# Attention kernel on eight cores: order of the opening stage, issuers of the first stack transfers, one PSUM bank, three orders on the transfer queue

### Which function is being tuned?

```python
def _L0_conv_ref(m, ...):            # m = group norm of x, shape (1, 256, 256, 256)
    m_norm = layer_norm(m) * ln_w + ln_b
    q, k, v = (to_heads(m_norm @ w.T) for w in (wq, wk, wv))     # 8 heads of 32
    gate = sigmoid(to_heads(m_norm @ wg.T + bg))
    # q, k, v and gate are multiplied by the mask
    logits = einsum('bihqd,bihkd->bihqk', q, k) / sqrt(32)       # 256 x 256 for each column and head
    logits = where(pair_mask, logits, -1e9)
    o = einsum('bihqk,bihkd->bihqd', softmax(logits), v) * gate
    return o @ wo.T + bo
x = x + _L0_conv_ref(_gn(x), ...)    # _gn: statistics over all rows and columns for each of 32 groups
```

### What was edited?

The k stack of unit 0 of column 0 is issued by ScalarE and not by SyncE, whose q stack of unit 1 follows at once. ScalarE drains k of column 1 before it issues the k stack of unit 3, and issues both k stacks of column 1 ahead of the two drains of g. TensorE runs the second v job ahead of the first sm unit, the first g job after it, and the other three sm units one after another; the second g job goes into job bank 2 (memory of the st buffers), for whose drain the first st unit now waits; the filler is 6 matmuls in place of 8 and 4. VectorE takes the row statistics of pair 1 ahead of the drain of k of column 1. The load of x for pair 3 stands ahead of the q stacks of pair 1. In the loop the last q stack of the next pair is issued ahead of the store of an output. Two pads are dropped and one shortened, so that SBUF tiles lie at other addresses.

```diff
--- before.py
+++ after.py
@@ -49,7 +49,7 @@
 KINDS = ("zt", "q", "k", "v", "g", "out")
 
 FIRST_BANK = {("zt", 0): 0, ("q", 0): 2, ("k", 0): 3, ("zt", 1): 1, ("v", 0): 2, ("q", 1): 0, ("k", 1): 1,
-              ("v", 1): 3, ("g", 0): 0, ("g", 1): 1}
+              ("v", 1): 3, ("g", 0): 0, ("g", 1): 2}
 
 
 def job_bank(kind, number, pair):
@@ -116,11 +116,8 @@
         bv_row = sb("bv_row", [P, HD])
         consts_col = sb("consts_col", [P, 6])
         keep = sb("keep", [P, NQ, I])
-        w_hi = {n: sb(f"w_hi_{n}", [P, NC, HD], F32R) for n in "vo"}
-        w_lo = {n: sb(f"w_lo_{n}", [P, NC, HD], F32R) for n in "vo"}
-        sb("pad_w", [P, 32])
-        w_hi.update({n: sb(f"w_hi_{n}", [P, NC, HD], F32R) for n in "qkg"})
-        w_lo.update({n: sb(f"w_lo_{n}", [P, NC, HD], F32R) for n in "qkg"})
+        w_hi = {n: sb(f"w_hi_{n}", [P, NC, HD], F32R) for n in "qkvgo"}
+        w_lo = {n: sb(f"w_lo_{n}", [P, NC, HD], F32R) for n in "qkvgo"}
         bias = {n: sb(f"bias_{n}", [P, NM]) for n in "qkvg"}
         lnw_col, lnb_col, bg_col = (consts_col[:, 2 * i:2 * i + 2] for i in range(3))
         lnwq_col = sb("lnwq_col", [P, NC])
@@ -139,9 +136,8 @@
 
 
 
-
         stack_at = nc.sbuf_base
-        stack_home = sb("stack_home", [P, 4 * NH * 2 * S + 112])
+        stack_home = sb("stack_home", [P, 4 * NH * 2 * S + 16])
         key_sums = sb("key_sums", [P, NM, 4, S])
         xb = sb("xb", [P, 2, NQ, 2, C])
         zt = [sb("zt_hi", [P, NC, 2 * S], F32R), sb("zt_lo", [P, NC, 2 * S], F32R)]
@@ -418,9 +414,8 @@
             load_x(1)
             sp.wait_ge(s_drained["q"], 1)
             stack_column(sp, "q", 0, 0, s_first_stack[0][0])
+            stack_column(sp, "q", 0, 1, s_first_stack[0][1])
             sp.wait_ge(s_drained["k"], 1)
-            stack_column(sp, "k", 0, 0, s_first_stack[0][0])
-            stack_column(sp, "q", 0, 1, s_first_stack[0][1])
             stack_column(sp, "k", 0, 1, s_first_stack[0][1])
             stack_column(sp, "q", 0, 3, s_first_stack[0][3])
             sp.wait_ge(s_drained["q"], 2)
@@ -435,11 +430,11 @@
                 sp.dma_start(qs[0][SHIFT_ROW + r:SHIFT_ROW + r + 1, :, 0:S].bitcast(F32),
                              shift[NH * r:NH * (r + 1), :].bitcast(F32)).then_inc(s_shift_row, 16)
             load_mask(1, 1)
+            load_x(3)
             stack("q", 1, 1, 0)
             stack("q", 1, 1, 1)
             stack("q", 1, 1, 2)
             stack("q", 1, 1, 3)
-            load_x(3)
 
             def body(pair, half, par, first, left):
                 even, odd = 2 * pair, 2 * pair + 1
@@ -453,10 +448,10 @@
                     stack("q", pair + 1, 1 - par, 2)
                 if left >= 1:
                     stack("k", pair + 1, 1 - par, 3)
+                if left >= 1 and not first:
+                    stack("q", pair + 1, 1 - par, 3)
                 if pair >= 2:
                     store_out(pair - 2, par)
-                if left >= 1 and not first:
-                    stack("q", pair + 1, 1 - par, 3)
                 load_rsum(even, 0)
                 if left >= 4:
                     load_x(pair + 4)
@@ -773,15 +768,16 @@
             drain_hi("k", 0, 0, 0)
             drain_hi("zt", 1, 0, 0)
             act.wait_ge(s_drained["k"], 1)
+            stack_column(act, "k", 0, 0, s_first_stack[0][0])
+            drain_hi("q", 1, 0, 0)
             stack_column(act, "k", 0, 2, s_first_stack[0][2])
-            drain_hi("q", 1, 0, 0)
+            drain_hi("k", 1, 0, 0)
             stack_column(act, "k", 0, 3, s_first_stack[0][3])
-            drain_hi("k", 1, 0, 0)
-            drain_hi("g", 0, 0, 0)
             act.wait_ge(s_drained["k"], 2)
             stack_column(act, "k", 1, 0, s_first_stack[1][0])
+            stack_column(act, "k", 1, 1, s_first_stack[1][1])
+            drain_hi("g", 0, 0, 0)
             drain_hi("g", 1, 0, 0)
-            stack_column(act, "k", 1, 1, s_first_stack[1][1])
             drain_hi("zt", 0, 1, 1)
             drain_hi("zt", 1, 1, 1)
             for i in range(2):
@@ -1036,8 +1032,8 @@
             drain("v", 0, 0, 0)
             drain("q", 1, 0, 0)
             maxes(0, 0)
+            row_statistics(1)
             drain("k", 1, 0, 0)
-            row_statistics(1)
             row_aggregate(1)
             maxes(0, 1)
             maxes(0, 2)
@@ -1386,15 +1382,14 @@
             run_job("v", 0, 0, 0, 0)
             run_job("q", 1, 0, 0, 0)
             run_job("k", 1, 0, 0, 0)
-            keep_warm(8)
+            run_job("v", 1, 0, 0, 0)
             run_sm(0, 0, 0, 0, 0)
-            run_job("v", 1, 0, 0, 0)
+            run_job("g", 0, 0, 0, 0)
             run_sm(0, 0, 0, 0, 1)
-            run_job("g", 0, 0, 0, 0)
             run_sm(0, 0, 0, 0, 2)
+            run_sm(0, 0, 0, 0, 3)
             run_job("g", 1, 0, 0, 0)
-            run_sm(0, 0, 0, 0, 3)
-            keep_warm(4)
+            keep_warm(6)
             run_job("zt", 0, 0, 1, 0)
             run_job("zt", 1, 0, 1, 0)
             keep_warm(18)
@@ -1407,6 +1402,7 @@
                 if first:
 
                     pe.wait_ge(s_drained["v"], 2)
+                    pe.wait_ge(s_drained["g"], 2)
                     run_st(even, 0, par, 0)
                     run_job("k", 0, pair, 1, par)
                 run_sm(odd, 1, half, par, 0)
```

### Where does the old version spend its time?

One profiled execution on the slowest core, in us unless ns is written; L12 is line 12 of the kernel. 1 busy time (PEld: TensorE's weight loads), 2 busy tenths in 40 slices (PEclk: granted clock), 3 DMA queues, 4 the chain that ended last, 5 costly groups with the idle time before them and its releaser, 6 DMA issues.

```text
span 735.6 us, 16471 instructions; the slowest of 8 cores (724.5 to 735.6 us)
## 1 busy us (share of the span) xinstructions
PE 587.3 (80%) x5085; PEld 505.6 (69%) x5085; DVE 554.7 (75%) x1130; ACT 244.1 (33%) x323; POOL 442.4 (60%) x444
## 2 busy tenths in 40 slices
PE   0184556445448888899999999999999999999894
PEld 0184546444448677788878879888888788798674
DVE  4877677777765665797887878878888888788663
ACT  0000121000002333455444545454454455455341
POOL 2131222121114656888889888988888899876653
PEclk9999999999999998999999999999999999999987
DMA  8999999999933683767768668678686687686622
GB/s 274 338 342 332 329 335 336 342 331 339 346 124 83 152 185 109 182 165 206 163 182 212 156 194 203 169 211 198 163 227 159 171 207 176 174 205 148 172 74 79
DMA packets 66922, 156.23 MB, mean 212 GB/s; under 512 B 10515, under 2 KB 19322, under 8 KB 58634
## 3 DMA queue, kind: packets, MB, share of 16 engines
q1 hardware_dynamic: 60134, 151.26, 71.4%
q10 hardware_dynamic: 6416, 3.33, 1.7%
q0 software_dynamic: 288, 0.59, 0.3%
HBM read 93.82 MB, written 10.47 MB: 142 GB/s over the span
## 4 chain that ended last, share of the span: by engine, by line
PE 30%; SPq 25%; DMA 23%; issue 6%; DVE 5%; POOL 5%; ACT 4%; ACTq 0%; DVEq 0%; POOLq 0%
DMA xs<-x_groups 16%; SPq L329 12%; SPq L354 9%; PE psum L1266 9%; PE psum L1328 5%; POOL key_sums L612 4%; PE psum L1305 4%; PE psum L1287 3%; DMA qs<-stage_q 3%; ACT probs L693 3%; PE psum L1277 3%; PE psum L1362 2%; DVE gn_stats L858 2%; PE psum L1344 2%; DMA xb<-x_own 1%
## 5 line engine op out<-in xcount | busy, mean ns | idle before, releaser
L858 DVE BATCH_NORM_STATS2 gn_stats<-xs 128x6 f32<-128x512 f32 x256 | 158.1, 681 | 56.6 <-DMA xs<-x_groups 56.3
L943 DVE TENSOR_REDUCE psum<-psum 128x2 f32<-128x512 f32 x256 | 164.8, 689 | 44.7 <-PE psum L1305 42.6
L612 POOL TENSOR_TENSOR key_sums<-probs 128x1024 f32<-128x1024 f32 x62 | 148.0, 2389 | 37.4 <-ACT probs L693 37.1
L693 ACT ACTIVATE probs<-psum 128x1024 f32<-128x1024 f32 x128 | 131.1, 1025 | 93.8 <-PE psum L1328 93.6
L1180 PE MATMUL psum<-tile_dev,mean_weight 128*128 128x8 f32 x128 | 36.4, 358 | 79.2 <-POOL tile_square L530 79.2
L1328 PE MATMUL psum<-qs,ks 99*128 99x256 f32 x512 | 84.2, 287 | 9.2 <-ACT probs L693 6.1
L1180 PEld LDWEIGHTS psum<-tile_dev,mean_weight 128*128 128x128 f32 x128 | 32.8, 317 | 83.7 <-issue 83.7
L1305 PE MATMUL psum<-ks,qs 97*128 97x256 f32 x512 | 85.7, 287 | 4.3 <-DMA ks<-stage_k 2.5
L528 POOL TENSOR_SCALAR tile_dev<-gn_stats,gn_pilot 128x8 f32<-128x8 f32 x64 | 19.8, 309 | 110.6 <-DVE gn_stats L858 97.4
L1305 PEld LDWEIGHTS psum<-ks,qs 97*128 97x128 f32 x512 | 74.7, 191 | 13.3 <-issue 8.0
L1328 PEld LDWEIGHTS psum<-qs,ks 99*128 99x128 f32 x512 | 70.9, 193 | 12.9 <-issue 12.4
(11 more groups left out here) (182 smaller groups left out, 1353.9 us busy)
## 6 DMA issues: line engine op xcount, KB each, us to landing
xs<-x_groups SPq DMA_DIRECT2D x64, 1024.0 KB, 29.1
qs<-stage_q SPq DMA_DIRECT2D x180, 128.0 KB, 2.7
ks<-stage_k SPq DMA_DIRECT2D x180, 128.0 KB, 2.6
xt<-x_own SPq DMA_DIRECT2D x16, 512.0 KB, 4.5
xb<-x_own SPq DMA_DIRECT2D x16, 512.0 KB, 5.4
rsum_all<-rsum_rows SPq DMA_DIRECT2D x31, 256.0 KB, 3.0
out<-xb SPq DMA_DIRECT2D x15, 512.0 KB, 4.6
rsum_rows<-rsum ACTq DMA_DIRECT2D x31, 64.0 KB, 2.4
```

What stands on the lines that cost most here:

```text
L612: nc.gpsimd.tensor_tensor(key_sums[:, m, :, :], probs[:, m, 0, :, :], probs[:, m, 1, :, :], ALU.add)\
L693: nc.scalar.activation(probs[:, unit // 2, unit % 2, :, :].rearrange("p g q -> p (g q)"), scores.rearrange("p b n -> p (b n)"), ACT.Exp).t ...
L858: last = nc.vector.bn_stats(gn_stats[:, j, n, :], xs[:, j % STAT_BUFFERS, n * STAT_CHUNK:(n + 1) * STAT_CHUNK])
L943: nc.vector.tensor_reduce(neg_max[:, :, unit + 4 * h], sm_psum[:, h, :].rearrange("p (q k) -> p q k", q=NQ), X, ALU.max, negate=True).then ...
```

### How long did it take before?

| what | value |
|---|---|
| median of 3 runs | 734.01 us (731.19 to 734.11) |
| the profiled execution: its own time, its span | 737.19 us, 735.6 us |
| PE, DVE, POOL, ACT busy | 80%, 75%, 60%, 33% |
| the chain that ended last | PE 30%, SPq 25%, DMA 23% |
| issue to landing: xt<-x_own (512 KB) | 4.5 us |
| issue to landing: ks<-stage_k, qs<-stage_q (128 KB) | 2.6 us, 2.7 us |
| issue to landing: out<-xb (512 KB) | 4.6 us |

### Did it help?

Change in run time: -0.4%.

The changed kernel takes 729.71 us (median of 11 runs), the kernel before 732.88 us (median of 11 runs beside it). The ratio is 0.996, with a 95% interval of 0.9945 to 0.9975: faster by 0.4%, some 3 us. The prediction said 729.8 us.

What follows compares the result with a forecast made beforehand. Between 228 and 280 us the path through stack transfers, sm units, maxima and shift binds, not TensorE's own work. Opening 1.7, shift wait 1, clock 1, loop 0.5 sum to 4.2: 734.0 - 4.2 = 729.8 us, range 724.5 to 735.0.

Steps and rivals of the forecast that it cites:

- the opening: Column 0's sm units: unit 1 starts near 241 us, last maxima near 247.5 for 249.46; counted as 1.7 us.
- the loop: ScalarE's 19.0 us wait for the last q stack shrinks; at most 0.6 us a pair, 0.5 us counted in all.
- The forecast's likeliest case: Whole kernel: faster by over 0.5%, chance 0.50, against 0.38 for within 0.5% and 0.12 for slower.
- most of it has other causes: Loop: most of the at most 0.6 us a pair was put down to other causes; 0.5 us counted in all.
- load of pair 3: Column 1's first st unit: 1 us back of its 1.98 us wait for the second shift, plus 1 us of clock.
- which the transposes and q jobs of pair 1 inherit: After the opening: its gain of 1.5 to 2 us passes on to pair 1's transposes and q jobs.
- a clock that might stay up: Stretch of the second shift: clock 0.81 cost about 3.4 us of 18; a third of it, 1 us, counted.
- The prediction's strongest way to a slower time: Opening: back-to-back units idle, the clock drops, first st unit waits for g; 738 us; slower by over 0.5%, chance 0.12.
- The two costs named for this case: Opening, slower case: 3.4 us for a clock dip and 1.5 us of waiting, outweighing an opening gain near zero.

### Why was the prediction right in its sum and wrong in its parts?

The forecast was 729.8 us, 4.2 us faster than 734.01 us. Measured were 729.71 us against 732.88 us for the kernel before beside it, a ratio of 0.996 (0.9945 to 0.9975): 3.2 us faster. That the time agrees to 0.1 us is luck twice over. The kernel before itself measured 1.1 us less than the 734.01 us that the forecast started from. And in the sum one term that was too large (the opening) and one that was too small (the loop) made up for each other in part. The forecast's likeliest case, faster by over 0.5%, did not come; 0.4% did.

**The main cause of the gain is the order in the loop.** With only that order put back, the last q stack of the next pair again issued behind the store of an output, the otherwise changed kernel took 734.47 us, 0.9998 (0.9972 to 1.0024) of the kernel before: no gain is left. The mean span of its eight cores was 0.7 us above that of the kernel before, while with the pads put back instead, on the same chip, it was 2.5 us below. The same edit alone on the kernel before gave 731.94 us, 0.9982 (0.9960 to 1.0003), and a mean span 1.2 us shorter. VectorE transposes the row maxima of each column once; from the fifth to the thirty-first of these, 26 columns, the mean of the cores was 371.2, 371.9, 371.1, 370.9 and 370.2 us in the five kernels with the new order, 371.1 on the mean, and 372.9, 373.6, 372.7, 372.7 and 373.2 us in the five with the old one, 373.0 on the mean: 1.9 us. How the lateness travels is seen in the chain of waits of the kernel before, 430 to 500 us (start, us, what):

```profile
455.67 0.53 SPq L380
...
456.36 0.59 SPq L329
456.95 0.05 issue
457.00 0.97 SPq L329
457.97 0.04 issue
458.01 3.66 DMA qs<-stage_q
...
461.81 0.04 ACT stage_q L675
461.86 0.55 issue
462.40 1.02 ACT probs L693
463.43 0.14 issue
463.56 0.74 PE psum L1328 x4
```

Line 380 is the store of 512 KB. The q stack is three transfers of 128 KB (line 329) behind it; the last starts to be issued at 458.01 and lands 3.66 us later. ScalarE may not drain the next q before it has landed, and ScalarE's program has the next exponentials behind that drain, so these come late and TensorE's next st unit with them. In the changed kernel the stack goes first. SyncE's queue before, and then after, the change:

```profile
453.69 1.88 SPq L329 DMA_DIRECT2D ks<-stage_k  x3
455.67 0.53 SPq L380 DMA_DIRECT2D out<-xb  x1
456.36 2.76 SPq L329 DMA_DIRECT2D qs<-stage_q  x3
```
```profile
445.03 1.84 SPq L325 DMA_DIRECT2D ks<-stage_k  x3
447.02 1.84 SPq L325 DMA_DIRECT2D qs<-stage_q  x3
448.97 0.51 SPq L376 DMA_DIRECT2D out<-xb  x1
```

The q stack now follows the k stack by 0.15 us, where it followed by 0.79. Between 300 and 700 us, on the mean of the pairs of all cores of the two profiles, the q stack landed 5.7 us after the end of the k stack's issue before and 4.6 us after it in the changed kernel. Of these 1.1 us, 0.8 are the time in which SyncE issued the store, 0.2 a quicker issue of the stack itself, and 0.1 a quicker landing. The wait behind the store's bytes is small: the last transfer landed 3.0 us after the start of its issue before and 2.9 us after (medians), so the 3.66 us of the pair shown are not the usual case. The Trainium skill, DMA: Bandwidth & Descriptors, section "Queues, rings and completion order", says that each DMA engine takes the descriptors of a ring in their order; by that a stack issued behind a store has its bytes to wait for, and the traces bear this out by some 0.1 us only. ScalarE's wait for that stack, 5.9 to 19.0 us by core in the kernel before, is at most 2.1 us on any core after.

**The step that failed most was the size of this term.** The prediction saw the wait of 19.0 us in 12 pairs and that TensorE was busy 31.35 of 32 us, and allowed 0.6 us a pair at most, but counted 0.5 us for the whole loop, because "most of it has other causes". TensorE's own list of waits was the better guide: 4.0 us for exponentials in six waits on the slowest core, 2.5 us on the mean of the cores, which fell to 1.2 and 1.3 us in the changed kernel. The profiles give 1.7 us from the fifth to the thirty-first transpose, and the times of the undone edit say 0.38% (0.9998 against 0.996), 2.8 us. With the edit undone that stretch grew by 2.0 us, but the two columns ahead of it shrank by 0.8 us. The difference between 1.2 us in the profiles and 2.8 us in the times is not located; the profiled execution with the loop put back was the fastest of its twelve.

**The edits don't add up, and why is open.** Alone, the mean spans changed by -1.4 us (load of pair 3), +0.8 (opening), -1.2 (loop) and +1.0 us (pads), 0.8 us of gain in all, where the whole change brought 0.4%, some 3 us. Alone, the load's move gave as much as the loop's order. Inside the change the loop's order is worth more than alone, and no run shows what makes it so; the changed kernel with the opening put back was not measured.

**The opening's 1.7 us came by half at the first shift, and was not inherited.** The prediction put the last maxima at 247.5 us for 249.46. From VectorE's first work on zt to its transpose for column 0 (the first shift) the mean of the cores fell by 1.5 us, from 22.9 to 21.4 us. But in the kernel before, the three cores with a low clock there had 24.1 us and the five others 22.1 us, so that an undisturbed core, such as the one that the prediction read, won some 0.8 us. And "which the transposes and q jobs of pair 1 inherit" was wrong: by the transpose for column 1 (the second shift) the new order is 0.7 us behind the old one, 43.2 us for 42.5. With the opening alone changed the kernel took 734.03 us, 1.0012 (0.9994 to 1.0029) of before. Three things are seen on the way.

First, the work that was moved out from between the units was put onto the path behind them. In the new order the four sm units come first, the second g job (2.6 us, its matmuls 0.63 us for 0.40 at the full clock) and six filler matmuls (1.1 us) stand behind the last of them, and the transposes of pair 1 behind those: they start at 249.23 us without any wait, while GpSimd has had the rows ready since 246.2 us. With that g job put ahead of the third unit, where TensorE waits 2.4 us for VectorE, the two stretches together fell from 43.2 to 41.8 us.

Second, the low clock. Cores of one kernel differ by it, in us from the first zt to the second shift: in the kernel before 41.8 with none and 43.5 with 6.8 us of it; in the changed kernel 42.6 with 3.4 us of it and 43.5 with 6.8. So each 3.4 us of low clock goes with some 0.9 us. The mean of the cores had 2.6 us of it there before and 5.5 us in the changed kernel; at that rate the difference is worth some 0.7 us, an estimate, as much as the 0.7 us by which the new order is behind. It has a part in the run with the g job early too, which had 2.6 us of low clock on the mean: its six cores with 3.4 us took 42.0 us, for 42.6 on the three such cores of the changed kernel, so about half of the 1.4 us is the place of the g job.

Third, ScalarE issues the two k stacks of column 1 ahead of its drains of g, and the transposes wait for that bank; with the g job early this held them for 0.32 us on the core looked at.

**The load of pair 3 did what was said.** The terms were 1 us for TensorE's wait for the shift and 1 us for a clock that might stay up. With the load alone moved the kernel took 731.81 us, 0.9973 (0.9948 to 0.9997), and the stretch from the second to the third shift fell from 16.6 us to 14.4 us on the mean of the cores, 2.2 us. In the kernel before that stretch had 14.6 to 19.2 us by core, and it was longest on the four of eight cores on which the clock fell at 278 to 280 us, for 3.4 or 6.8 us; two of these had the longest waits for the shift, 1.98 us. With the load moved no core waited for the shift or had the low clock there. The mechanism is shown; how much it is worth inside the change is less clear, since with the load put back there the kernel still took 731.36 us, 0.9968 (0.9947 to 0.9988), and that stretch 15.1 us, with waits of up to 1.29 us and no low clock.

**The reverse side.** The prediction's strongest way to a slower time was that idle units bring the low clock into the opening. This happened on every core (a clock of 0.89 or 0.79 between 236 and 252 us). Its price was set too high: the 3.4 us are lost clock and not lost time, and in the opening of the kernel before 6.8 us of low clock went with only 1.7 us more. By the estimate above it cost some 0.7 us here. (The two costs named for this case, 3.4 and 1.5 us, come to 738.9 us on 734.0, not 738.)

The dropped pads alone gave 1.0030 (1.0003 to 1.0058); put back into the changed kernel they gave 0.9948 (0.9922 to 0.9974) of before. They are no part of the gain. They may cost a little: the commonest length of a pair in the loop is 28.5 us in all five kernels with the pads and 28.6 us in all five without them. The times don't settle it.

### What carries over to other kernels?

On a queue that issues small transfers which someone waits for and large ones which nobody waits for soon, put the large one behind: its issue alone (0.5 to 0.8 us here) makes the small one late. Do so even if the engine that shows the wait is only a third busy: look at what stands behind the wait in that engine's program. When work is moved out of a gap between two waits, find the place where it lands and what stands behind it, or the gain is given back one stage later. Before a gain is passed on to the next stage, list every engine's last work ahead of that stage; here two of them, TensorE's g job and ScalarE's drains, stood one behind the other. And read a stage on several cores: one core had hidden that the old opening was slow only where the clock was low.

### What did the runs show of the hardware?

The low clock came in stretches of 3.4, 6.8 or 10.2 us, and the cores of one execution differ in where it falls. In the kernel before, one core had it from 242 and again from 280 us, two only from 240 and 241 us, three only from 278 to 280 us, and two nowhere before 680 us. In the changed kernel all eight have it once, from 242 to 246 us. (The 10.2 us were seen on one core with the loop put back, and on several near the end of the kernel.) Over all runs the slowest core of an execution is 7.4 to 7.9 us behind the fastest in the kernel before, and 5.2 to 5.9 us in the kernels that keep both the new opening and the new loop; the slowest core sets the time. What narrows it is not shown.

One late transfer of 8 KB (the shift) can cost twice: the wait itself, 1.98 us on the slowest core, and the half clock of the 6.8 us behind it. The second doesn't always follow: with the load of pair 3 put back into the changed kernel, a wait of 1.29 us had no low clock behind it.
